# Two-step chunks at the end of the second group, with the first fold of its degree sums made ahead of them

## What was changed

The last eight steps of the second group come as four chunks of two steps (384 KB each) instead of two chunks of four; there are 52 chunks in all instead of 50, over the same bytes. A chunk of two steps is added into the first half of the partial sums. The first fold, which adds the second half into the first, is made ahead of the first two-step chunk, and the second fold after the last of them. The first group is as it was.

```diff
-STEPS = ((4,) * 16, (4,) * 16, (2, 2) + (4,) * 14 + (2, 2))
+STEPS = ((4,) * 16, (4,) * 14 + (2,) * 4, (2, 2) + (4,) * 14 + (2, 2))
...
                     dve.wait_ge(chunk_summed, c.index)
-                    nc.vector.tensor_tensor(part[:, :], part[:, :], src, ALU.add).then_inc(chunk_summed, 1)
-
-            def fold_sums(g):
-
-                for f in range(FOLDS):
-                    width = (SUM_STEPS >> f + 1) * GROUPS[g] * P
-                    if f == 0:
-
-                        dve.wait_ge(chunk_summed, GROUP_END[g])
-                    else:
-
-                        dve.wait_ge(sums_folded, g * FOLDS + f)
-                    nc.vector.tensor_tensor(sums[g][:, 0:width], sums[g][:, 0:width], sums[g][:, width:2 * width],
-                                            ALU.add).then_inc(sums_folded, 1)
+                    if c.steps < SUM_STEPS:
+                        dve.wait_ge(sums_folded, c.group * FOLDS + 1)
+                    nc.vector.tensor_tensor(part[:, 0:c.width], part[:, 0:c.width], src,
+                                            ALU.add).then_inc(chunk_summed, 1)
+
+            def fold_sums(g, f, added):
+
+
+                dve.wait_ge(chunk_summed, added)
+                if f:
+                    dve.wait_ge(sums_folded, g * FOLDS + f)
+                width = (SUM_STEPS >> f + 1) * GROUPS[g] * P
+                nc.vector.tensor_tensor(sums[g][:, 0:width], sums[g][:, 0:width], sums[g][:, width:2 * width],
+                                        ALU.add).then_inc(sums_folded, 1)
...
             for c in CHUNKS[0:SUMMED]:
+                steps = STEPS[c.group]
+                if c.steps < SUM_STEPS == steps[c.number - 1]:
+
+                    fold_sums(c.group, 0, c.index)
                 add_chunk(c)
-                if c.number + 1 == len(STEPS[c.group]):
-                    fold_sums(c.group)
+                if c.number + 1 == len(steps):
+                    for f in range(0 if c.steps == SUM_STEPS else 1, FOLDS):
+                        fold_sums(c.group, f, c.index + 1)
```

## The computation

```python
deg = clip(sum(adj, axis=1) + 1, 1, None)
h = (adj @ x + x) / deg
z = concat([x, h], axis=1) @ W + b
out = relu(z)
out = out / maximum(norm(out, axis=1), 1e-12)
result = layernorm(x + out)      # over the 64 features
```

## Baseline

| what | value |
|---|---|
| time, median of 3 runs | 125.38 us (123.42 to 126.44) |
| profiled execution, time | 123.02 us |
| profiled execution, span of the slowest core (core 7) | 121.5 us (cores: 119.9 to 121.5) |
| busy: TensorE matmul, VectorE, ScalarE | 89.4, 73.1, 21.4 us |
| HBM read | 35.72 MB |
| adj chunks, median from issue to landing: 1024 KB, 768 KB, 256 KB, 128 KB | 33.0, 28.5, 11.9, 16.9 us |
| chain that ended last | DMA 49%, SyncE's queue 30%, TensorE 9%, issue 5%, VectorE 4% |

### Its profile

How to read it: one execution, slowest core, us unless ns; L and a number is a source line. 1 busy time by engine, 2 the same in 40 slices (tenths; PEclk the granted TensorE clock), 3 DMA queues, 4 the chain that set the end, 5 groups by cost and what they waited for, 6 DMA issues and landing times.

```text
span 121.5 us, 2048 instructions; the slowest of 8 cores (119.9 to 121.5 us)
## 1 busy us (share of the span) xinstructions
PE 89.4 (74%) x744; PEld 50.3 (41%) x744; DVE 73.1 (60%) x90; ACT 21.4 (18%) x58; POOL 1.0 (1%) x9
## 2 busy tenths in 40 slices
PE   0000099999999999999999999959375488819910
PEld 0000022486565445545555657514122134819900
DVE  3000034758686696777789668979897488403551
ACT  0000005031203111121311131050021301004230
POOL 3000000000000000000000000000000000000000
PEclk9999999999999999999999999999999999995997
DMA  3899899999999999999999999999999999997020
GB/s 35 281 259 318 272 338 345 324 337 343 361 302 321 378 337 324 337 348 359 338 314 339 342 326 360 348 318 338 346 295 320 299 321 341 362 312 242 23 76 14
DMA packets 7786, 36.11 MB, mean 297 GB/s; under 512 B 992, under 2 KB 1760, under 8 KB 5600
## 3 DMA queue, kind: packets, MB, share of 16 engines
q1 hardware_dynamic: 7488, 33.82, 84.7%
q10 hardware_dynamic: 288, 2.16, 5.6%
HBM read 35.72 MB, written 0.26 MB: 296 GB/s over the span
## 4 chain that ended last, share of the span: by engine, by line
DMA 49%; SPq 30%; PE 9%; issue 5%; DVE 4%; ACT 1%; DVEq 0%; ACTq 0%
DMA ring<-adj 49%; SPq L192 29%; PE last_ps L443 7%; DVE sums L302 2%; PE hT_ps L432 1%; PE zn_ps L514 0%; PE deg_ps L528 0%; ACT hT L248 0%; DVE out_sb L403 0%; ACT std L260 0%; DVE z L341 0%; DVE y L375 0%; DVE stats L385 0%; DVE square L349 0%; SPq L190 0%
## 5 line engine op out<-in xcount | busy, mean ns | idle before, releaser
L432 PE MATMUL hT_ps<-ring,x_sb 128*64 128x512 f32 (+1 forms) x256 | 57.4, 572 | 23.6 <-DMA x_sb<-x 15.2
L302 DVE TENSOR_TENSOR sums<-sums,ring 128x2048 f32<-128x2048 f32 (+1 forms) x28 | 56.7, 2024 | 19.9 <-DMA ring<-adj 19.6
L432 PEld LDWEIGHTS hT_ps<-ring,x_sb 128*64 128x64 f32 x256 | 18.4, 141 | 48.9 <-issue 43.0
L298 DVE TENSOR_TENSOR sums<-ring 128x1024 f32<-128x1024 f32 (+1 forms) x4 | 4.3, 1089 | 15.1 <-DMA ring<-adj 15.1
L461 PEld LDWEIGHTS last_ps<-identity,x_sb 128*128 128x128 f32 x64 | 7.7, 191 | 6.3 <-issue 6.3
L443 PE MATMUL last_ps<-xw,ring 128*64 128x65 f32 x256 | 9.7, 244 | 0.0
L477 PEld LDWEIGHTS z_self_ps<-w_neigh_pair,x_pairs 128*128 128x128 f32 x64 | 7.8, 191 | 4.7 <-issue 4.7
L443 PEld LDWEIGHTS last_ps<-xw,ring 128*64 128x64 f32 x256 | 9.5, 160 | 0.3
L461 PE MATMUL last_ps<-identity,x_sb 128*128 128x128 f32 x64 | 9.3, 288 | 0.0
L477 PE MATMUL z_self_ps<-w_neigh_pair,x_pairs 128*128 128x128 f32 x64 | 9.1, 285 | 0.0
L242 ACT ACTIVATE xw<-z_self_ps 128x512 f32<-128x512 f32 x8 | 4.8, 598 | 19.0 <-PE z_self_ps L477 19.0
(11 more groups left out here) (43 smaller groups left out, 29.9 us busy)
## 6 DMA issues: line engine op xcount, KB each, us to landing
ring<-adj SPq DMA_DIRECT2D x16, 1024.0 KB, 33.0
ring<-adj SPq DMA_DIRECT2D x16, 768.0 KB, 28.5
ring<-adj SPq DMA_DIRECT2D x14, 256.0 KB, 11.9
x_sb<-x ACTq DMA_DIRECT2D x1, 2048.0 KB, 13.9
ring<-adj SPq DMA_DIRECT2D x4, 128.0 KB, 16.9
out<-out_sb SPq DMA_DIRECT2D x1, 224.0 KB, 2.0
params_sb<-params ACTq DMA_DIRECT2D x1, 64.0 KB, 17.2
out<-out_sb SPq DMA_DIRECT2D x1, 32.0 KB, 1.5
```

The costliest lines, as they stand in the source:

```text
L298: nc.vector.tensor_tensor(to, src[:, 0:half], src[:, half:c.width], ALU.add).then_inc(chunk_summed, 1)
L302: nc.vector.tensor_tensor(part[:, :], part[:, :], src, ALU.add).then_inc(chunk_summed, 1)
L432: last = nc.tensor.matmul(hT_ps[g][half * D:(half + 1) * D, 0:c.cols], x_sb[:, j, :], ring[:, c.slot, s * c.cols:(s + 1) * c.cols], start= ...
```

## Expected

Loads of adj set the pace to the second group's end, then TensorE on core 7 and loads on core 4. A gain of 0 to 0.8 us, say 0.5, gave 125.38 - 0.5 = 124.9 us, range 123.0 to 126.6.

## Measured

New time over old: 1.0154, so slower.

The changed kernel takes 125.60 us (median of 20 runs, 124.41 to 126.42), the kernel before 124.91 us beside it (20 runs, 122.52 to 126.44): 0.69 us or 0.55% more by the medians. The ratio of the executions that were not disturbed, those near each kernel's own fastest one, is 1.0154, with a 95% interval of 1.0104 to 1.0205; it stands above the medians' ratio because of the kernel before only the lowest few count in it. In a later set of runs the changed kernel stood at 1.0024 (0.9964 to 1.0085), with equal medians of 126.74 us. So the change brings nothing, and costs between nothing and 1.5%.

The account below looks back on a forecast made before the run.

Parts of the forecast that it names:

- The saving of about 0.76 us on TensorE: Second group's end, core 7: four products instead of eight left when the last bytes land, about 0.76 us off the chain.
- the chain of core 7, the slowest: From the second group's last landing at 101.2 us TensorE carries the slowest core to the end; about 0.76 us goes.
- The standstill I expect to stay, moved along with TensorE: Core 7, among the degree products: TensorE's unexplained pause of 2.58 us stays and shifts with TensorE.
- On core 4 the end hangs on the loads instead: the last of them lands at 111.2 us: Core 4's end: loads set it, the last landing at 111.2 us, and TensorE follows closely.
- The earlier fold and two more adds fit between landings: VectorE, second group's last chunks: the earlier fold and two more adds fit between landings of chunks.
- the folds were worth nothing: VectorE, second group's end: 1.9 us sooner, worth nothing because folds ended at 104.8 us, ahead of degree products at 105.8 us.
- nothing is gained where the loads set the end: Cores such as core 4: same bytes, same time, no gain beyond a later chunk's issue released 0.9 us sooner.
- The rival, that slots freed two chunks later make the queue run thin: Third-group loads: queue thin by one 768 KB chunk, some 2.3 us, giving about 127.7 us; slower by over 2% 0.06.

## Looking back

### Why the prediction was wrong

The main cause of the outcome: in both kernels the end is set by two waits of TensorE for the next 256 instructions of its own stream, which come as 16 KB transfers late under the loads of adj, and not by the second group's tail that the change shortens. What the change saves is lost in those waits. That the waits set the end was shown by moving the boundaries: with 99 more instructions at the head of TensorE's stream the changed kernel and the one before both ran at 0.9887 of the time of the kernel before (intervals 0.9852 to 0.9923 and 0.9843 to 0.9932), with no difference between them. With one whole block of 256 instructions there instead, the pauses were back at their two places. That the saving is lost in them is read from the traces.

- The forecast was 0.5 us less than before, 124.9 us; measured were 0.69 us more, 125.6 us, inside the range but on the other side.
- The saving of about 0.76 us on TensorE was right as a mechanism and nearly right in size: the last chunk's products took 0.87 us instead of 1.52 us, so 0.65 us. The step that failed is the next one, that the chain of core 7, the slowest, would be shorter by it at the end. Between this tail and the end lie two waits that end with a transfer and not with TensorE's own work, and the sum passed the saving through both: in the mean TensorE's last product ended at 116.05 us instead of 114.89 us.
- "The standstill I expect to stay, moved along with TensorE" was wrong. It ends some 1.35 us after the end of an instruction transfer, however early TensorE gets there: on core 7 it lasted 2.13 us instead of 2.58 us, and on two other cores, where the transfer came early, 0.4 us or nothing. The prediction had the pause of 2.58 us in its sum as a constant that shifts, though the trace put it down to nothing. An unexplained term on the chain was the place to look.
- It overlooked the second boundary, 256 instructions on, ahead of the last 56 products. In the kernel before four cores show a pause of 0.8 to 1.4 us there and one of 0.6 us. In the changed kernel's first profile all eight stand still there, for 0.9 to 3.0 us from one weight load to the next, in a later one three; on the slowest core of the first the last products began at 115.09 us, though their data had landed by 114.5 us. In the mean TensorE went on behind the first boundary 0.27 us sooner than before, but the transfer for the second began at 111.60 us instead of 110.27 us. That the loads ended later accounts for 0.53 us of the 1.16 us by which the last product came later (113.78 against 113.25 us); the rest, 0.63 us, is the longer way from the last landing to the last product.
- "On core 4 the end hangs on the loads instead: the last of them lands at 111.2 us" misread the chain of the kernel before. Loads landed there until 113.17 us, and what followed 111.21 us was a pause of the same kind, ahead of the last products:

```profile
111.34 0.48 PE last_ps L443 x9
111.82 0.66 issue
112.48 1.87 PE last_ps L443 x50
```

- On the slowest core the last 56 products also took 3.2 us instead of 1.9 us: the granted clock was 0.56 in that stretch, after a pause, against 1.00 on the same core before. The prediction had no term for this.
- "The earlier fold and two more adds fit between landings" was wrong. VectorE worked from 98.4 to 104.6 us without a pause but for its own results, since each half add took 0.96 us and 0.17 us of waiting, against 1.76 us for a whole one. With the early fold alone the kernel stood at 1.0046 (1.0012 to 1.0080).
- That the folds were worth nothing was right: they ended at 104.6 us on core 4, ahead of the degree products at 106.1 us. That nothing is gained where the loads set the end was right too: with the boundaries moved, both kernels end 0.86 to 0.88 us behind the last landing in the mean, and take the same time.
- The rival, that slots freed two chunks later make the queue run thin, was wrong as a cause: with 16 slots the changed kernel stood at 1.0040 (0.9992 to 1.0087), with 14 beside it at 1.0024 (0.9964 to 1.0085).

What stays open: why the last instruction transfer came later in the changed kernel. With the boundaries at these places it began, in the mean of a profile, 3.3 to 4.2 us after the boundary ahead of it in the five profiles with the early fold, and 2.6 to 2.7 us in the two without it, and a longer ring did not undo that; this points to the fold on VectorE, but how it would delay the transfer is not shown. And how much slower the change is: 0.55% by the medians of the first set, nothing in the second, where the second pause was rarer.

### What to carry to other kernels

A pause in the chain that the profile puts down to nothing can be a term with a cause of its own, as it was here: count the engine's instructions between two such pauses (here 256), and look whether an instruction transfer has ended ahead of each restart (here some 1.35 us ahead). Where the end of the kernel waited for one, the 0.65 us of work saved ahead of it brought nothing; 99 instructions put where the engine waited anyway moved the boundary to where the wait could be worked off on most cores. Both kernels with the 99 waits ran 1.1% below the kernel before, more than the change aimed at; with a hundred instructions of another kind the runs were too few to confirm it, and on a few cores the moved boundary still set the end. With the 99 instructions the standstill came 99 places earlier in the program, so a small difference between two versions is compared with the boundaries moved in both.

### What the runs showed of the hardware

Under the loads of adj the transfer of a 16 KB block came late: for the last boundary of the kernels before and after it began 1.5 to 5.1 us after TensorE had begun the block before, and took 0.9 to 2.1 us itself; the next one, with the loads at their end, began 1.2 to 1.4 us after its boundary on 12 of the 16 cores. TensorE went on some 1.35 us after the transfer's end. A wait that is met at once, at the head of TensorE's stream, took 0.11 us of issue (99 of them ran from 2.1 to 12.7 us).

The granted clock was lower behind some of the pauses and not behind others. On core 4 of the changed kernel it was 1.00 up to the pause at 113.2 us and 0.56 in the stretch of the last 56 products, on core 0 of the changed kernel 0.89 between 114 and 117 us. On core 4 of the kernel before, with a pause of 0.7 us, it was 1.00; on core 7 of the changed kernel, after one of 1.96 us, it stayed at 1.00 and the same 56 products took 1.85 us. Core 4 of the changed kernel:

```profile
112.00:113.20 1.20, 1.11 (x24) 0.90 (x24) 1.09 (x7) 0.00 (x0) 0.00 (x0) 1.00 0.20 67
113.20:115.00 1.80, 0.00 (x0) 0.00 (x0) 0.72 (x7) 0.67 (x3) 0.00 (x0) 0.89 0.04 13
115.00:118.40 3.40, 3.18 (x56) 3.04 (x56) 0.07 (x2) 1.10 (x3) 0.00 (x0) 0.56 0.19 69
```

The columns are: window, its length, busy time of TensorE, its weight loads, VectorE, ScalarE and GpSimd, then the granted clock, the DMA share and GB/s. In the middle one TensorE does nothing, and in the last one its granted clock is 0.50 up to 118.0 us and 1.00 behind that.
